# The last expert layer: four turns in one lane, or two lanes of two turns

### What does this kernel compute?

```python
def _L3_ffn_ref(x, Wm, bm, expert_emb, W1, b1, W2, b2, Wo, bo):
    H, E, K = (8, 16, 2); HD = D // H; I = 512 // H          # HD 16, I 64
    h = x @ Wm + bm
    t = h.reshape(bs * L_ * H, HD)
    w = jax.nn.softmax(t @ expert_emb, axis=-1)
    topw, topi = jax.lax.top_k(w, K)
    hmid = jax.nn.gelu(jnp.einsum('td,edi->tei', t, W1) + b1, approximate=False)
    eo = jnp.einsum('tei,eio->teo', hmid, W2) + b2
    sel = jnp.take_along_axis(eo, topi[:, :, None], axis=1)
    comb = (sel * topw[:, :, None]).sum(axis=1)
    return comb.reshape(bs, L_, d) @ Wo + bo
```

### What was edited?

`head_experts` takes a second argument `s`, a set of buffers and banks. Set 1 is the one of before; turns 0 and 1 run with it in the expert lane. Set 0 lies in buffers that the attentions leave free at the end; turns 2 and 3 run with it in the attention lane, behind the last class attention. In set 0 the two hidden buffers are two banks each, two products fill one, and one gelu reads 1024 columns. Semaphores of the last two layers are merged to make room, some yields are gone, and the `ORDER` lists of all engines are new, in the earlier stages too.

```diff
+HEADS = ((2, 3), (0, 1))
...
+    expert_jobs = [job for job in jobs if job[1] < 3] + [(i, 3) for i in HEADS[1]]
+    last_heads = [(i, 4) for i in HEADS[0]]
...
+        class Heads:
+            def __init__(self, s, parts, stack, hidden, out_bank, hid, rows, spread, lg, q, gates, sums, top, places,
+                         chosen):
+                self.wide = 2 - s
+                self.hidden, self.out_bank = hidden, out_bank
...
+        heads_of = (
+            Heads(0, qp[:], qS[:].rearrange("p j k -> p (j k)"), (0, 2), 4, pT[:].rearrange("p n (a k) -> p (n a) k", a=2),
...
+            Heads(1, ring_flat.bitcast(bf16)[:, 0:3 * T].rearrange("p (n k) -> p n k", n=3),
+                  ex[:].rearrange("p j k -> p (j k)").bitcast(bf16), (5, 6), 7,
...
+        def heads_over(eng, i, s):
+            j = HEADS[s].index(i)
+            if j:
+                eng.wait_ge(*of("x_done", HEADS[s][j - 1], 8))
+            elif s:
+                experts_over(eng, (i, 3))
+            else:
+                eng.wait_ge(*of("x_done", turns - 1, 7))
...
-                    pe.matmul(bank(5 + n % 2), w1s[:, ep * P:(ep + 1) * P], st3[0:KS3, 4 * a + h, :],
-                              start=True, stop=True).then_inc(sem("f3_in"), 1)
+                    for w in range(f.wide):
+                        last = pe.matmul(bank(f.hidden[n % 2] + w), w1s[:, ep * P:(ep + 1) * P],
+                                         f.stack[0:KS3, 4 * a + h + w, :], start=True, stop=True)
+                    last.then_inc(sem(f"f3_in_{s}"), 1)
...
-                    act.activation(hid3[:, n % 8, :], bank(5 + n % 2), ACT.Gelu, bias=W["l3_b1"][:, ep:ep + 1])\
-                       .then_inc(sem("f3_mid"), 1)
+                    at, b = f.wide * n % 8, f.hidden[n % 2]
+                    act.activation(f.hid[:, at:at + f.wide, :].rearrange("p w k -> p (w k)"),
+                                   ps[:, b:b + f.wide, :].rearrange("p w k -> p (w k)"), ACT.Gelu,
+                                   bias=W["l3_b1"][:, k % NEP:k % NEP + 1]).then_inc(sem(f"f3_mid_{s}"), 1)
...
-            play(ORDER["ACT"], a=lane(jobs, lambda i, a: attention(i, a) if a < 3 else class_attention(i)),
-                 f=lane(jobs, lambda i, n: layers[n](i)))
+            attentions = (attention, attention, attention, lambda i, a: class_attention(i), lambda i, a: head_experts(i, 0))
+            layers = (selu_experts, bit_layer, silu_experts, lambda i: head_experts(i, 1))
+            play(ORDER["ACT"], a=lane(jobs + last_heads, lambda i, a: attentions[a](i, a)),
+                 f=lane(expert_jobs, lambda i, n: layers[n](i)))
```

More of the change, by code:

```diff
@@ L118 @@
 }
+PARTS = {
+    "l3_ps": ("l3_k_ps", "l3_v_ps", "l3_q_ps", "l3_s", "l3_pT_ps", "l3_pT_ps_both", "l3_head_ps", "l3_o_ps"),
+    "l3_act": ("l3_k", "l3_q", "l3_exp_0", "l3_exp_1", "l3_exp_2", "l3_exp", "l3_pT_act"),
+    "l3_dve": ("l3_v", "l3_max", "l3_p", "l3_pT_dve", "l3_head"),
+    "f3_ps": ("f3_h_ps", "f3_lg", "f3_gT_ps", "f3_o_ps"),
+    "f3_act": ("f3_h", "f3_exp"),
+    "f3_dve": ("f3_parts", "f3_lgm", "f3_gate_0", "f3_gate", "f3_gT"),
+}
 ORDER = {
     "PE": (
[13 rows of a table removed]
[16 rows of a table added]
     ),
     "ACT": (
[8 rows of a table removed]
[11 rows of a table added]
     ),
     "DVE": (
[12 rows of a table removed]
[13 rows of a table added]
     ),
     "POOL": (
-        "a33 f a10 f a11 f a24 f3 a2 f a4 f a7 f3 a3 f a6 f4 a13 f a9 f a3 f a6 f5 a2 f292 "
+        "a33 f a10 f a11 f a24 f3 a2 f a4 f a7 f3 a3 f a6 f4 a13 f a9 f a3 f a6 f4 a2 f3 a f a f a f a2 f a4 f a "
+        "f a f a2 f a f a f a f a f a f a f a f2 a f2 a f2 a f a3 f a2 f a f a f a f a f a f a2 f a f a f2 a "
     ),
     "SP": (
-        "a50 f4 "
+        "a50 f a f a "
     ),
@@ L279, in flamingo @@
[L279 to L282, removed]
+        ring_flat = ring[:].rearrange("p r a f -> p (r a f)")
+        class Heads:
[3 more added lines that the diff above has]
+                self.hidden, self.out_bank = hidden, out_bank
+                self.qp = parts
+                self.stack = stack.rearrange("p (h k) -> p h k", h=H3)
+                self.hid = hid
+                self.gate = spread.rearrange("p (n k) -> p n k", n=4)
+                self.first = rows[:, 0, :]
+                self.oh = rows[:, 1:3, :].rearrange("p a (r e) -> p a r e", e=E3)
+                self.spread = rows[:, 2, :]
+                self.gates3 = rows[:, 2, :].rearrange("p (n q g e) -> p n g q e", q=NEP, g=4, e=2)
+                self.GT = rows[:, 3, :]
+                self.part = rows[:, 0:2, :]
+                self.sums = rows[:, 2:4, :]
+                self.lg, self.q = lg, q
+                self.gates, self.gsum, self.mx, self.ix, self.ixf = gates, sums, top, places, chosen
+                self.rows = nc.dram_tensor(f"f3_gate_rows_{s}", [P, T], f32).ap()
@@ new lines, in flamingo @@
+        kf_flat = kf[:]
+        heads_of = (
+            Heads(0, qp[:], qS[:].rearrange("p j k -> p (j k)"), (0, 2), 4, pT[:].rearrange("p n (a k) -> p (n a) k", a=2),
+                  vA[:].rearrange("p t h v -> p (t h v)").rearrange("p (a k) -> p a k", a=4),
+                  kS[:].rearrange("p j k -> p (j k)").bitcast(f32), oT[:, 0, :], oT[:, 1, :],
+                  oT[:, 2, :].rearrange("p (r e) -> p r e", e=E3), kf_flat[:, 64:96],
+                  oT[:, 3, 0:256].rearrange("p (r e) -> p r e", e=8),
+                  oT[:, 3, 256:512].bitcast(u32).rearrange("p (r e) -> p r e", e=8),
+                  kf_flat[:, 0:64].rearrange("p (r e) -> p r e", e=2)),
+            Heads(1, ring_flat.bitcast(bf16)[:, 0:3 * T].rearrange("p (n k) -> p n k", n=3),
+                  ex[:].rearrange("p j k -> p (j k)").bitcast(bf16), (5, 6), 7,
+                  hT[:].rearrange("p a c k -> p (a c) k"), rl[:], ring_flat[:, 0:4 * T], lg,
+                  acc[:].rearrange("p t d -> p (t d)"), gates[:], gsum[:], mx8[:], ix8[:], ixf[:]),
+        )
@@ L319, in of, with part_of @@
             return sem(f"{name}_{i}"), n
+        def part_of(name, j, s=None):
+            group = next(group for group, names in PARTS.items() if name in names)
+            count, per = PARTS[group].index(name) + 1, len(PARTS[group])
+            return sem(group if s is None else f"{group}_{s}"), per * j + count
         def projected(i, a):
@@ L517, in experts @@
                     root(1)
-                if n == 3:
-                    yield
[L520 to L550, removed]
@@ L552, in _, with head_experts, gate_in @@
-            play(ORDER["POOL"], a=lane(jobs, attention), f=lane(jobs, experts))
+            def head_experts(i, s):
+                j, f = HEADS[s].index(i), heads_of[s]
+                spread_rows = f.rows.rearrange("(k r) t -> k r t", r=8)
+                def gate_in(k):
+                    pool.dma_start(f.gate[:, k % 4, :], spread_rows[k].unsqueeze(1).to_broadcast([8, HD3, T]))\
+                        .then_inc(sem(f"f3_gate_in_{s}_{k % 4}"), 16)
+                yield
+                pool.wait_ge(*part_of("f3_parts", j, s))
+                for k, part in enumerate(X_PARTS):
+                    pool.dma_start(f.stack[HD3 * k:HD3 * (k + 1), :, :], f.qp[:, part, :])\
+                        .then_inc(sem(f"f3_stack_{s}"), 16)
+                yield
+                pool.wait_ge(sem(f"f3_stack_{s}"), 16 * NSEG * (j + 1))
+                pool.wait_ge(*part_of("f3_gT", j, s))
+                pool.dma_start(f.rows, f.GT).then_inc(sem(f"f3_rows_out_{s}"), 16)
+                yield
+                pool.wait_ge(sem(f"f3_rows_out_{s}"), 16 * (j + 1))
+                done = 0
+                for k in range(4):
+                    gate_in(k)
+                for k in range(N3):
+                    yield
+                    a, ep = divmod(k, NEP)
+                    if k + 4 < N3:
+                        pool.wait_ge(sem(f"f3_prod_{s}"), N3 * j + k + 1)
+                        gate_in(k + 4)
+                    if ep:
+                        pool.wait_ge(sem(f"f3_prod_{s}"), N3 * j + k + 1)
+                        if done:
+                            pool.wait_ge(sem(f"f3_acc_{s}"), (N3 - 2) * j + done)
+                        pool.tensor_tensor(f.sums[:, a, :], f.sums[:, a, :], f.part[:, done % 2, :], ALU.add)\
+                            .then_inc(sem(f"f3_acc_{s}"), 1)
+                        done += 1
@@ L557, in _ @@
+            play(ORDER["POOL"],
+                 a=lane(jobs + last_heads, lambda i, a: head_experts(i, 0) if a == 4 else attention(i, a)),
+                 f=lane(expert_jobs, lambda i, n: head_experts(i, 1) if n == 3 else experts(i, n)))
         @block.tensor
@@ L775, in class_attention @@
                 yield from start_attention(i, 3)
-                pe.matmul(ps[0:DK3, 0, :], W["l3_wi"][:], cT[i][:], start=True, stop=True).then_inc(sem("l3_k_ps"), 1)
+                pe.matmul(ps[0:DK3, 0, :], W["l3_wi"][:], cT[i][:], start=True, stop=True).then_inc(sem("l3_ps"), 1)
```

(208 more changed lines are left out.)

71 lines of the change are left out of this document (24 added, 47 removed), and 73 rows, old and new, of the table ORDER.

### What does the profiler show before the change?

How to read it: one execution, slowest core, us unless ns; L and a number is a source line. 1 busy time by engine, 2 the same in 40 slices (tenths; PEclk the granted TensorE clock), 3 DMA queues, 4 the chain that set the end, 5 groups by cost and what they waited for, 6 DMA issues and landing times. The chain is left out here.

```text
span 1735.5 us, 21148 instructions
## 1 busy us (share of the span) xinstructions
PE 1286.3 (74%) x7708; PEld 644.0 (37%) x7708; DVE 971.0 (56%) x2496; ACT 788.9 (45%) x1128; POOL 391.0 (23%) x456
## 2 busy tenths in 40 slices
PE   2567897979877696647656797897988868575756
PEld 2324464644554362222312344344445531111111
DVE  2346657565787877859673645535544562424242
ACT  0044654727546371523533174372564336373645
POOL 4505020211114043340202002010000025252524
PEclk9768898988989797758568898897999968685959
DMA  8403131231313121020110102001000012222121
GB/s 259 97 9 72 44 79 32 68 67 30 81 50 66 35 66 19 14 48 2 19 19 20 19 2 36 2 19 19 2 1 1 1 30 92 56 72 67 61 73 61
DMA packets 49222, 78.57 MB, mean 45 GB/s; under 512 B 15056, under 2 KB 34272, under 8 KB 48496
## 3 DMA queue, kind: packets, MB, share of 16 engines
q0 software_dynamic: 18752, 34.69, 8.1%
q1 hardware_dynamic: 25616, 25.25, 7.0%
q10 hardware_dynamic: 4752, 17.30, 3.5%
HBM read 52.63 MB, written 2.10 MB: 32 GB/s over the span
## 5 line engine op out<-in xcount | busy, mean ns | idle before, releaser
L1409 DVE TENSOR_REDUCE nm<-ps 128x4 f32<-128x1024 f32 x160 | 190.5, 1220 | 88.0 <-PE ps L655 86.8
L1259 ACT ACTIVATE hT<-ps,w_l_b 128x512 f32<-128x512 f32 x256 | 158.0, 684 | 89.8 <-PE ps L1012 87.1
L455 POOL DMA_DIRECT2D kS<-kp x144 | 81.2, 571 | 452.0 <-PE ps L684 450.0
L845 PEld LDWEIGHTS ps<-l_ring,hT 128*128 128x128 f32 x1152 | 152.8, 204 | 58.6 <-issue 56.6
L845 PE MATMUL ps<-l_ring,hT 128*128 128x128 f32 x1152 | 159.1, 291 | 10.3 <-DVE acc L1555 6.1
L1012 PE MATMUL ps<-ex,w1s 96*128 96x512 bf16 x256 | 106.3, 459 | 76.9 <-ACT hT L1259 40.1
L864 PE MATMUL ps<-xT,l_ring 128*128 128x512 f32 x288 | 156.8, 646 | 2.9 <-DMA l_ring<-in_l_wio 1.2
L1187 ACT ACTIVATE ex<-ps,l_exp_bias 128x512 f32<-128x512 f32 x144 | 99.0, 688 | 116.1 <-PE ps L864 113.7
L1631 DVE SCALAR_TENSOR_TENSOR hT<-ex,rl 128x512 f32<-128x512 f32 x144 | 100.1, 708 | 92.5 <-ACT rl L1188 64.8
L1138 ACT ACTIVATE pT<-ps 128x1024 f32<-128x1024 f32 x128 | 128.2, 1023 | 44.0 <-PE ps L684 43.1
L393 POOL TENSOR_TENSOR rstd<-vare,mhalf 128x4 f32<-128x4 f32 x40 | 43.2, 1081 | 464.9 <-DVE vare L1326 391.0
(11 more groups left out here) (259 smaller groups left out, 2169.0 us busy)
## 6 DMA issues: line engine op xcount, KB each, us to landing
l_ring<-in_l_wio ACTq DMA_DIRECT2D x33, 512.0 KB, 3.6
l_ring<-f_gate_rows POOLq DMA_DIRECT2D x64, 256.0 KB, 3.6
kS<-kp POOLq DMA_DIRECT2D x144, 64.0 KB, 3.6
qS<-qp SPq DMA_DIRECT2D x144, 64.0 KB
w_l_w<-in_l_w SPq DMA_DIRECT2D x3, 1024.0 KB
ex<-l_ring POOLq DMA_DIRECT2D x24, 128.0 KB, 4.6
pT<-in_l_wo SPq DMA_DIRECT2D x1, 2048.0 KB
m<-in_mask_q POOLq DMA_DIRECT2D x4, 512.0 KB, 4.5
```

The source lines that it names most:

```text
L455: pool.dma_start(kS[row:row + DH, :, :], kp[64 * g:64 * g + 64, part, :])\
L845: last = pe.matmul(bank(7)[:, t * P:(t + 1) * P], hT[:, e % 2, fc, t * P:(t + 1) * P], wo[:, fc * P:(fc + 1) * P], start=fc == 0, stop=fc ...
L1259: act.activation(hid3[:, n % 8, :], bank(5 + n % 2), ACT.Gelu, bias=W["l3_b1"][:, ep:ep + 1])\
L1409: ins = dve.tensor_reduce(nm[:, 2 * b:2 * b + 2, :, j].rearrange("p t g -> p g t"), ps[:, sl:sl + 2, :].rearrange("p g (t k) -> p g t k", ...
```

### What were the times without the change?

| | |
|---|---|
| time, median of 3 runs | 1733.57 us (1733.03 to 1737.12) |
| the profiled execution's own time | 1737.35 us |
| its span | 1735.5 us |
| mean granted TensorE clock | 0.83 |
| busy over the span: TensorE, VectorE, ScalarE, GpSimd | 74%, 56%, 45%, 23% |
| busy from 1468 to 1556 us (88 us): TensorE, VectorE, ScalarE, GpSimd | 57.53, 31.41, 48.17, 35.06 us |

### What happened to the run time?

Run time went down by 6.4%.

| | before | after |
|---|---|---|
| median | 1735.34 us (1733.03 to 1737.75) | 1625.47 us (1622.22 to 1633.17) |
| profiled execution, its span | 1737.35, 1735.5 us | 1623.01, 1621.2 us |
| mean granted TensorE clock | 0.83 | 0.857 |
| first product of the last layer | 1400 us | 1388 us |
| from there to the end | 335.5 us | 233.2 us |

The ratio of the times is 0.9364, 95% interval 0.9332 to 0.9396. The same work stands in the tail (TensorE has 925 and 927 instructions there, in the profile), but it takes 102 us less. The other 12 us of the difference between the two spans lie ahead of the tail.

The account below looks back on a forecast made before the run. Bound: the tail's attention lane, with ScalarE and TensorE shared by two layers. From about 1427 us, 2 x 33 + 32 x 4.5 = 210 us ends near 1637 us; wide gelus shorten lone passes a little, so 1632 us, range 1606 to 1662.

Parts of the forecast that it names:

- each engine waits for the other in every pass: Old tail loop: ScalarE busy 22.34 of 28 us, TensorE 21.14, each waiting for the other; a second layer fills the waits.
- The start of the attention lane: Tail: the attention lane can begin only when the last class attention is over, about 1427 us.
- some microseconds: Earlier stages: their rewritten orders could move the start of the tail by some microseconds either way.
- The sum after that start: Attention lane in the tail: 2 x 33 us outside the loops plus 32 passes of 4.5 us average, 210 us.
- the floor given for it: Where both loops run: one pass of each needs at least 4 x 0.684 + 2 x 1.023 = 4.8 us of ScalarE.
- What fills an opening: Tail, layers of about 33 us outside their loop: one layer's opening, waits and closing are filled by the other lane.
- The wide gelus: Attention lane: gelus of 1024 columns need about 34 us a layer, not 44, and shorten its lone passes a little.

### Why was the prediction right, and where its steps were off?

In the last layer each turn of 512 tokens has an opening, a loop of 16 passes and a closing. In a pass TensorE fills PSUM banks with hidden values (the hidden banks), ScalarE takes four gelus of 512 columns from them, or two of 1024, and TensorE multiplies the results out again.

The main cause of the measured outcome is that two turns of the last layer run woven into each other: with the two turns written one behind the other on every engine, and all else as changed, the kernel took 1695.2 us in place of 1625.5. The second cause is that two of the four turns got four hidden banks in place of two, so that four products in place of two can stand ahead of ScalarE: without the weaving, and with gelus of 512 columns, that is the difference between 1725.5 and 1699.8 us. A ladder of runs, each from the second on with one thing more than the one above it; the ratio is to runs of the old kernel at the same time:

| kernel | median us | step | ratio |
|---|---|---|---|
| before | 1735.3 | | 1 |
| own buffers for turns 2 and 3, new earlier orders; not woven, two products ahead | 1725.5 | -10 | 0.9915 |
| and four products ahead | 1699.8 | -26 | 0.9790 |
| and the turns woven | 1631.4 | -68 | 0.9377 |
| and gelus of 1024 columns | 1625.5 | -6 | 0.9364 |

The medians of the old kernel went from 1735.3 to 1740.6 us between these runs. By the ratios the four steps are about 15, 22, 72 and 2 us. The steps of the depth and of the weaving are clear of noise and each a single change; the first step holds two changes, and the last is not clear of noise.

The forecast was 1632 us, in a range from 1606 to 1662; measured were 1625.5. The direction and the size hold. The step that said that each engine waits for the other in every pass, and that a second turn would fill this time, was right: in the middle of the woven loops ScalarE is busy 20.00 of 20 us, where it was busy 22.34 of 28. Some other steps were off, and their errors cancelled in part, so that the sum came within 7 us is in part luck.

**The start of the attention lane**, which works turns 2 and 3 behind the last class attention. It was put at about 1427 us, where the kernel before had it, and the last class attention was over at about 1417 us. The prediction allowed for some microseconds here. What brought them is not settled: the old earlier orders under the new tail took 1632.0 us, the new ones under the old tail 1734.5 us, so the orders alone brought 2 to 7 us in the medians, no more than executions of one kernel differ by.

**The sum after that start** was 2 x 33 + 32 x 4.5 = 210 us; measured were 1621.2 - 1416.9 = 204 us. Both of its terms were mis-sized. From the stretches of the changed kernel, the loops took about 60 and 61 us (1445 to 1505, 1548 to 1609), 121 in place of 144; what lies outside them took about 28, 43 and 12 us, 83 in place of 66. (Some passes also run beside an opening, so that 32 of 4.33 us make more than 121.) The loops are shorter because a pass of both turns takes 4.33 us, not 5.2. Even the floor given for it, 4.8 us, was too high, because it added up mean durations (684 and 1023 ns), and gelus that follow each other without a wait overlap: one of 512 columns comes every 0.58 us in a full stretch (39 in 22.81 us), so that 4 x 0.58 + 2 x 1.01 = 4.3 us, which is what the loops take (a wide gelu follows another after 1.01 us: four of them fill 4.15 us, the last 1.11 us long). In the Trainium skill, the page "ScalarE: Activation LUTs", section "What ACT_TABLE_LOAD costs", says that back-to-back ACTIVATEs overlap by about 93 ns; the trace is near it, with about 0.10 us here (0.684 - 0.58).

**What fills an opening.** The prediction said that the opening and closing of one turn would be filled by the other. Between the first pair of turns and the second this failed, and it is why the time outside the loops came out too short in the sum. The two turns of a pair run in step, close together (one group of 32 closing products at 1505 us), and open together: from 1509 to 1548 us VectorE does the top-two searches of both turns, one behind the other, and is busy 34.2 of 39 us. The chain of waits in that stretch of the changed kernel (L1803 and L1810 are the searches):

```profile
1509.08 0.93 PE ps L1061 x2
...
1516.36 2.55 DVE mx L1803 x32
...
1520.25 2.55 DVE oT L1803 x32
...
1523.52 4.63 DVE ix L1810 x33
...
1528.40 4.72 DVE oT L1810 x33
...
1541.47 2.33 DMA f_gate_rows<-rl
...
1544.08 3.75 DMA l_ring<-f_gate_rows
...
1548.83 1.06 PE ps L1094 x8
```

Two openings in 39 us still beat two of 33 us one behind the other. By estimate, 64 passes of 3.07 us make 196 of the 335.5 us of the old tail and leave 139 us outside the loops; 32 pairs of 4.33 us make 139 of the new 233 us and leave 95 us. So of the 102 us about 58 came from the loops and 44 from what lies outside. What is put outside here holds the slow first passes of a turn too: in the kernel before, the first ones were 4.4 us apart (1516.55 and 1520.99 us in turn 1), and the granted clock was 0.50 where turn 0 had its first ones (1433 to 1447 us).

**The wide gelus** were credited with about 10 us of ScalarE in each of two layers (34 in place of 44; by the figures given, 32 x 1.023 is 33), and a little of the lone passes. They brought 6 us in all by the medians, 2 by the ratios, which is not clear of noise. The part that was missed is what came with them: four hidden banks. They shorten a lone pass from 3.07 to 2.3 us with gelus of 512 columns, and to 2.2 us with those of 1024, because ScalarE no longer runs dry while TensorE works on the products that lead out of the hidden banks. In the Trainium skill, the page "Perfetto Trace Analysis", section "Matmuls", advises that independent groups of matmuls rotate through different PSUM banks, so that one is evacuated while the next is computed. The runs bear this out: with at most two products ahead ScalarE ran dry in each pass, though the banks were used in turn, and four products ahead brought 26 us over 32 passes.

The gains need not add up. Depth and weaving fill the same idle time of the loops: a lone pass with four banks and wide gelus takes 2.2 us, and so does each of two woven passes. So in the loops of turns 2 and 3 the weaving had nothing left to fill. By estimate, of the 70 us that the kernel lost without the weaving (1695.2 in place of 1625.5) about 29 lie in the loops of turns 0 and 1, with 32 passes of 3.07 in place of 2.17 us, and about 41 outside the loops. The weaving was measured only with the depth already in two of the turns. What the weaving brings with two products ahead in all turns was not tried, and neither was a start of the two lanes half a turn apart, which the openings suggest.

### What carries over to other kernels?

Where two engines wait for each other in a short loop, first look at how many results stand ready for the slower one when the other turns to its second task; here a deeper set of banks filled a lone loop as well as a second piece of work did, 2.2 us a pass either way. Weaving two pieces pays beyond that where they have long stretches outside the loop, but two pieces that run in step put these stretches on top of each other, on the same engine. For a floor, take the spacing of starts in a full stretch and not the mean duration of a group.

### What was not expected of the hardware?

Where the turns are not woven, the time of a turn's last layer went with how soon TensorE's clock came back after the opening, in the two executions compared here. In the kernel before, two layers of 82 us had a mean granted clock of 0.75. With the new earlier orders alone, and the same instructions in the tail, layers of 83, 85 and 85 us had 0.71, 0.68 and 0.68. In their openings the two first products took 2.09 us, where the kernel before had 1.14 us. In one of the layers of 85 us the eight products out of the hidden banks were back at 0.99 us, from 1.87, 46.3 us after the first product of the layer (1561.87 to 1608.18 us), and in the kernel before after 40.9 us (1570.45 to 1611.38 us). In the profiled execution with the new earlier orders a start of the tail 7 us sooner was lost in this way. The ten executions of that kernel fit this: the four below 1731 us had mean clocks of 0.831 to 0.840, the six above 1733 us 0.824 to 0.832. What made the clock come back later stays open. In the changed kernel the woven loops run at 0.98 to 1.00, and the openings, at 0.61 to 0.74, are slow.
